# The first edge stage: a three-turn hardware loop over 196 pairs written out whole

**Profile.** One profiled execution on the slowest core, in us unless ns is written; L12 is line 12 of the kernel. 1 busy time (PEld: TensorE's weight loads), 2 busy tenths in 40 slices (PEclk: granted clock), 3 DMA queues, 4 the chain that ended last, 5 costly groups with the idle time before them and its releaser, 6 DMA issues. The chain is left out here.

```text
span 6365.8 us, 99593 instructions
## 1 busy us (share of the span) xinstructions
PE 4764.4 (75%) x19239; PEld 3524.6 (55%) x19239; DVE 4620.2 (73%) x7803; ACT 3449.0 (54%) x11432; POOL 3244.3 (51%) x3615
## 2 busy tenths in 40 slices
PE   0116555989953997788888779999887999978947
PEld 0114444655633885566666556666655666656736
DVE  5842696766765433599999569999947999966644
ACT  0012463333321332388888539999925999974323
POOL 0037776555540110477777557777745777762000
PEclk9997776988976998899999889999988999999979
DMA  2112213888862100599999559999846999962000
GB/s 83 43 49 70 68 32 90 257 243 242 257 170 47 50 2 19 165 280 282 281 279 282 158 159 274 274 275 275 255 120 198 275 274 275 275 206 50 3 17 20
DMA packets 772652, 1062.58 MB, mean 167 GB/s; under 512 B 162417, under 2 KB 617446, under 8 KB 772222
## 3 DMA queue, kind: packets, MB, share of 16 engines
q1 hardware_dynamic: 590050, 615.65, 30.1%
q0 software_dynamic: 129056, 389.87, 23.6%
q10 hardware_dynamic: 53312, 54.60, 2.4%
HBM read 720.59 MB, written 337.54 MB: 166 GB/s over the span
## 5 line engine op out<-in xcount | busy, mean ns | idle before, releaser
L2375 POOL DMA_INDIRECT at_kv<-kvrows,at_pick x1176 | 1140.0, 969 | 656.4 <-issue 324.7
L2444 ACT ACTIVATE at_kv<-at_kv,at_att 128x64 f32<-128x64 f32 x4704 | 1238.2, 336 | 7.4 <-DVE at_att L2526 7.4
L2425 PE MATMUL at_pm<-at_wv,at_same 128*128 128x256 f32 x4704 | 1210.9, 380 | 0.0
L2423 PE MATMUL at_pm<-at_kv,at_same 128*128 128x320 f32 x2352 | 876.1, 454 | 246.3 <-ACT at_new L2464 224.3
L2491 DVE TENSOR_TENSOR at_qk<-at_pq,at_kv 128x1536 f32<-128x1536 f32 x588 | 1030.0, 1752 | 26.7 <-PE at_pq L2412 26.3
L2497 DVE TENSOR_REDUCE at_own<-at_qk 128x24 f32<-128x1536 f32 x588 | 1032.1, 1755 | 10.3
L2425 PEld LDWEIGHTS at_pm<-at_wv,at_same 128*128 128x128 f32 x4704 | 896.8, 191 | 249.1 <-issue 2.5
L2444 ACT ACTIVATE at_wv<-at_kv,at_att 128x64 f32<-128x64 f32 x3528 | 955.7, 335 | 0.0
L2412 PE MATMUL at_pq<-at_qw,at_here 128*128 128x256 f32 x2352 | 630.3, 392 | 134.7 <-DMA at_qw<-places 106.1
L2423 PEld LDWEIGHTS at_pm<-at_kv,at_same 128*128 128x128 f32 x2352 | 401.3, 190 | 492.8 <-issue 265.1
L2387 POOL TENSOR_TENSOR at_wv<-at_kv,at_att 128x512 f32<-128x512 f32 x588 | 620.2, 1055 | 0.0
(11 more groups left out here) (660 smaller groups left out, 7991.1 us busy)
## 6 DMA issues: line engine op xcount, KB each, us to landing
o_sums<-at_new SPq DMA_DIRECT2D x588, 320.0 KB
at_qw<-places SPq DMA_DIRECT2D x1176, 128.0 KB
o_sums<-ga_new ACTq DMA_DIRECT2D x196, 272.0 KB
g_ut<-places SPq DMA_DIRECT2D x392, 132.0 KB
at_here<-masks SPq DMA_DIRECT2D x196, 256.0 KB
ga_spread<-o_ranks SPq DMA_DIRECT2D x98, 256.0 KB, 4.6
at_spread<-o_ranks SPq DMA_DIRECT2D x98, 256.0 KB
masks<-at_here SPq DMA_DIRECT2D x98, 256.0 KB, 5.3
```

Of the source, the lines that this page charges most:

```text
L2375: pool.indirect_dma_start(out=kv[:, c, t, 0:KV], out_offset=None, in_=g.kvrows[:, :], in_offset=bass.IndirectOffsetOnAxis(ap=pick[:, c // ...
L2423: pe.matmul(p[:, 0:SUM1], picks, kv[:, c, t, 2 * G1 * DG:KV + D], start=True, stop=False)
L2425: mm = pe.matmul(p[:, DG:SUM1], picks, wv[:, c % 4, t, h, :], start=False, stop=(h == G1 - 2))
L2444: ins = act.activation(made, kv[:, c, t, (G1 + h) * DG:(G1 + h + 1) * DG], ACT.Copy, scale=att[:, c // 2 % 2, k, h:h + 1])
```

**Timings so far.**

- time, median of 3: 6378.68 us (6372.73 to 6386.91)
- the profiled execution: time, span: 6367.6 us, 6365.8 us
- instructions: 99593
- TensorE busy (matmul), share of the span: 4764.4 us, 75%
- VectorE, ScalarE, GpSimd busy: 4620.2, 3449.0, 3244.3 us
- mean granted TensorE clock: 0.912
- first and last segment-sum matmul of the changed stage: 1099.1 and 1835.0 us
- fetched over the two instruction queues: 1.08 and 1.38 MB

**Computes.**

```python
h = (x @ W.T).reshape(n, H, D)                       # H = 8 heads, D = 32
h_src, h_dst = h[src], h[dst]
alpha = einsum('ehd,hd->eh', h_src, a_src) + einsum('ehd,hd->eh', h_dst, a_dst)
enc = relu(edge_attr @ edge_W.T + edge_b).reshape(-1, H, D)
alpha = alpha + sum(enc * h_dst, axis=-1)
alpha = where(alpha >= 0, alpha, 0.2 * alpha)
ex = exp(alpha - segment_max(alpha, dst)[dst])
attn = ex / segment_sum(ex, dst)[dst]
out = segment_sum(h_src * attn[..., None], dst) + bias
```

**Change tried.** All five engines of `attend0` call `straight_steps` in place of `ring_steps`: every step is written out, with the step number a constant, and no engine loops in this stage. The step bodies, buffers, credits and order are the same.

```diff
+def straight_steps(body, total, first, last):
+
+    for n in range(-first, total + last):
+        body(n, 0, n)
...
-                ring_steps(sp, step, EP, FETCH, 0, LOOP0, RING0)
+                straight_steps(step, EP, FETCH, 0)
...
-                ring_steps(pool, step, EP, ASK, 0, LOOP0, RING0)
+                straight_steps(step, EP, ASK, 0)
...
-                ring_steps(pe, step, EP, ATTR, ADD, LOOP0, RING0)
+                straight_steps(step, EP, ATTR, ADD)
...
-                ring_steps(act, step, EP, ENC, KEEP, LOOP0, RING0)
+                straight_steps(step, EP, ENC, KEEP)
...
-                ring_steps(dve, step, EP, ATTR - 1, WEIGH, LOOP0, RING0)
+                straight_steps(step, EP, ATTR - 1, WEIGH)
```

**Forecast.** The prediction took a ring of waits to pace the stage, DMA engines close behind. Between 11 us for jumps and 31 us from loop against tail rates it took 17 us saved: 6362 us, 8 times in 10 between 6340 and 6380.

**Outcome.** New time over old: 0.9886, so faster.

The kernel with the stage written out takes 6305.68 us (median of 4, 6302.43 to 6313.06) against 6379.35 us (now the median of 4), a ratio of 0.9886 with a 95% interval of 0.9869 to 0.9903: 74 us faster, over four times the 17 us forecast, and outside the stated range.

The account below looks back on a forecast made before the run.

Parts of the forecast that it names:

- No single engine is full: In the edge stage, no engine was taken to be the limit, though TensorE idled 53.9 us ahead of target-row matmuls.
- a ring of waits: In the edge stage, engines waiting on one another were taken to set the pace.
- the DMA engines close behind: In the edge stage, DMA engines were the next limit, at best 0.93 busy at 279 GB/s in the written-out tail.
- The jumps: Two jumps back of the stage's loop, at pairs 64 and 112: 5.7 us each, 11 us in all, the lower price.
- The price of the register form: Register arithmetic in 144 of 196 steps; loop against tail differs by 0.22 us a pair, 31 us at most.
- The upper bound, 31 us: Loop at 3.98 us a pair against tail at 3.76, over 144 pairs, if all the difference belongs to the loop.
- gathers less: The stage's tail gathers less towards its end, so the saving was taken down from 31 to 17 us.
- The saving was predicted to pass through to the program: The stage lies in series with the rest, so what it saves the program saves: 17 us.
- The rival, stalls of some 6 us for fetching the longer code: Stage's longer code fetched through busy DMA engines stalls every engine, about 54 us against 17 won, near 6415 us; slower 0.11.
- every 20 pairs: How often the code-fetch stall of some 6 us was assumed to come over the stage's 196 pairs.

**Why the prediction was too small.**

The main cause: the edge stage was paced by SyncE's own stream of instructions, which issues the stage's fetches. In the hardware loop it took 22.6 instructions and 3.98 us for a pair of tiles, with no wait in 550 us; written out it takes 16.5 instructions and 3.59 us. Writing out SyncE alone gained 58 us of the 74 (6318.05 against 6376.15 us), and writing out the four other engines without it gained nothing (6377.54 us, ratio 1.0003).

**"No single engine is full" was the step that failed.** The forecast took the stage to be paced by a ring of waits among engines that each had time to spare, with the DMA engines close behind. It was read from the busy table, the DMA share and the waits of TensorE and GpSimd. SyncE does not stand in that table, since issuing is not counted as busy. The sign was there: from 1130 to 1680 us TensorE's matmuls waited 21.2 us for window rows and GpSimd 175 us for indices, both fetched by SyncE, and the list of SyncE's own waits over that stretch was empty. SyncE made others wait and waited for nobody: its next step started when its last was through, although the text on the kernel before has every step start at a semaphore. The DMA engines were not close behind either: at a share of 0.92 they carried 275 GB/s after the change, and 316 GB/s when SyncE issued faster still.

**The jumps were priced about right, but were the small part.** 5.7 us were forecast for each of the two; SyncE's stops at them lasted 4.4 and 4.6 us, 9 us together, out of the 56 us by which the stage became shorter. A loop with two turns of 80 steps, one jump fewer, was no faster (ratio 1.0009, interval 1.0000 to 1.0019); half of the whole gain for each jump would have shown there, 5 us would not.

**The price of the register form was mis-sized twice.** The upper bound, 31 us, compared 3.98 us for a pair in the loop with 3.76 us in the written-out end. That rate was taken from 1690 us on, but SyncE left the loop only at 1695.6 us, and TensorE used a window 5 to 8 us after SyncE asked for it, so part of the stretch was still fed by the loop. From 1700 us on, TensorE's target-row matmuls (stretch, length, busy and count, clock, DMA share, GB/s) and SyncE's table reads (count, ns min/median/max, first and last start) in the kernel before give the cleaner figure:

```profile
1690.00:1700.00 10.00, 2.06 (x6) 0.74 0.92 260
1700.00:1770.00 70.00, 23.26 (x80) 0.94 0.92 274
```

```profile
L1580 SPq TENSOR_LOAD <-first_o_base x40: 262/272/996, 1700.0 to 1769.1; - x40
```

Both are 20 pairs in 70 us, 3.5 us for a pair, close to what the written-out stage then ran at (3.57). With 3.57 the sum is (3.98 - 3.57) x 144 = 59 us, jumps included, and the stage became 56 us shorter. The second error was to take the bound down by almost half because the end "gathers less"; gathering was not what bound the stage, for with window rows made constants it did 304 gathers in 470 us against 264.

**The saving was predicted to pass through to the program, and it did.** 56 of the 61 us between the two profiled spans lie in the stage. The medians lie 74 us apart, interval 62 to 84; the other 13 us come from which executions were profiled: that of the kernel before took 6367.6 us, 11.8 us under its median, and that of the kernel after 6306.57 us, 0.9 us over.

**The rival, stalls of some 6 us for fetching the longer code, did not come.** Its "every 20 pairs" came from no row. Written out, SyncE stood over 0.4 us between two instructions only twice from 1130 to 1600 us (1.2 and 0.7 us), and both were waits for TensorE; its stops of 0.36 us stood in the loop as well.

**A smaller part lies in the other engines.** With SyncE alone written out the stage took 727.2 us, with all five 721.3 us; the other engines still jumped there, and SyncE, no longer always the slowest, waited 10.8 us for TensorE in 470 us, about half of it soon after their jumps. The 12 us between the two medians (6318.05 and 6305.68 us) are at the edge of what the two intervals can tell apart.

After the change SyncE is still the pacing engine: with its two table reads for each pair replaced by constants, which leaves out the look-up of the rows that a tile needs, the kernel took 6231.02 us, 75 us less. There SyncE waited 164.9 us for TensorE in a stretch of 470 us, and TensorE had no idle moment; the DMA engines were full too, at a share of 1.01 and 316 GB/s, and which of the two is the next limit stays open.

**What to carry to other kernels.**

When engines wait for small transfers, look at the queue that issues them before looking at bandwidth: list its own waits, and if there are none, and no long gaps between its instructions, count what it executes for one step. That makes it the suspect; shortening its stream alone is the test, and here it brought 58 of 74 us. On such a queue each register operation, address and wait value costs its own time and the time between two instructions, so write the steps out or take table reads out of it (moving transfers to another queue was not tried here). On the engines that wait, the same work was free as long as SyncE set the pace: taking it out of them alone gained nothing. A rate taken from the end of a loop as a model for written-out code has to start after the last fetch that the loop issued has been used.

**What the runs showed of the hardware.**

On SyncE every instruction, however small, was followed by some time before the next, 26 to 65 ns for nearly all and 44 ns in the median; with the longer stops this is 1.09 us of the 3.98 us for a pair in the loop. A register operation lasted 29 to 164 ns, a wait was recorded with 17 ns, a table read took 272 ns in the median, the issue of a window's DMA 333 ns.

Every 22 us before and every 28 us after, SyncE stopped for some 0.36 us. In both kernels the stops lie exactly 128 of its recorded instructions apart, and in the loop they fall at the same places of the body in each turn. So they go by the place in the code and not by time; no semaphore explains them, and their cause was not tried.

A jump back of the 48-step body stopped SyncE for 4.4 and 4.6 us (2.8 us at the one jump of the 80-step body); at the first, ScalarE and VectorE stood 3.3 and 3.2 us.

TensorE's granted clock from 1130 to 1600 us was 0.91 before, with 48.5 us idle, and 0.95 after, with 28.0 us idle, both a mixture of its levels of 1.2 and 2.4 GHz. With window rows made constants it had no idle time and 1.00, the 2.4 GHz level throughout. The total of idle time does not settle it: with all engines but SyncE written out it was 42.4 us and the clock 0.87. The mean target-row matmul went from 435 ns (before, 1130 to 1680 us) to 409 (after, 1130 to 1600 us) and, with the constant rows, 386 ns.

A DMA share of 0.92 at 275 GB/s was not the ceiling: the same transfers ran at 316 GB/s once SyncE issued them faster.
